# Loads through staging memory on SyncE's queue in an attention and low-rank feed-forward layer

### What does this kernel compute?

```python
qkv = einsum('btc,oc->bto', x, w_qkv)            # x: 8 x 2048 x 1024, w_qkv: 3072 x 1024
attn = where(causal, einsum('bhqd,bhkd->bhqk', q, k) * 64 ** -0.5, -inf)
a = clip(attn, -100, 100); e = exp(a - max(a))
p = e / (sum(e) + 1e-6) + 1e-8
p = p / sum(p)
y = einsum('bto,co->btc', einsum('bhqk,bhkd->bhqd', p, v), w_proj)
x = layernorm(x + y)
P = x @ U1                                        # 1024 x 256
Hd = gelu(P @ V1 + b1)                            # 256 x 4096
Q = Hd @ U2                                       # 4096 x 256
out = layernorm(x + Q @ V2 + b2)                  # 256 x 1024
```

### Which lines change?

x and the weights of pair 0 are loaded as fp32 on SyncE's queue and cast by VectorE, ScalarE and GpSimd. The weights of pairs 1 to 7, w_proj, U1 and the first quarter of V1 and U2 come in 70 loads of 256 KB through three staging buffers on the same queue, cast by GpSimd or, from load 42 on, every second one by ScalarE. The other three quarters of V1 and U2 stay on GpSimd's casting queue, behind the last exponential and the last transpose but one; V1 and U2 lie in memory by quarters. The residual loads move from ScalarE's queue to SyncE's. The ranks and two constants of the scheduler get new values. Cut to its core:

```diff
--- before.py
+++ after.py
@@ -122,6 +122,22 @@
 OUTS = ([("wp", t) for t in range(12)] + [("v2", t) for t in range(4)]
         + [("wp", t) for t in range(12, 16)] + [("v2", t) for t in range(4, 16)])
 OUT_NO = {s: n for n, s in enumerate(OUTS)}
+
+
+XCAST = ["dve", "act", "dve", "act", "pool", "dve", "act", "pool"]
+NSTG = 70
+
+
+def cast_by(k):
+
+    return "act" if k >= 42 and k % 2 == 0 else "pool"
+
+
+def cast_no(k):
+
+    if k < 42:
+        return k + 1
+    return (k - 42) // 2 + 1 + (42 if k % 2 else 0)
 
 
...
+    done = ("mm",) + unit_of(95) + (3,)
+    for k in range(NSTG):
+        after = [(("wc", k - 3), 0.1)] if k >= 3 else [(("xl", 7), 0.0)]
+        step("SP", "wl", ("wl", k), 0.65, after)
+        if k < 42:
+            last = ("mm", k // 6, ("q", "k", "v")[k % 6 // 2], 3, 3)
+        elif k < 58:
+            last = done
+        elif k < 62:
+            last = ("fill", NTT * 7, 0)
+        else:
+            last = ("exp", duo_last(66), 1)
+        step("ACT" if cast_by(k) == "act" else "POOL", "wc", ("wc", k), 0.75,
+             [(("wl", k), 2.2), (last, 0.1)])
 
     done = ("mm",) + unit_of(95) + (3,)
     step("DVE", "vsum", ("vsum",), 2.2, [(("ev",) + unit_of(95), 0.1)])
-    for q in range(13):
-        after = [(done, 0.1)]
-        if q == 4:
-            after.append((("fill", NTT * 7, 0), 0.1))
-        if q == 5:
-            after.append((("exp", duo_last(66), 1), 0.1))
...
+    for q in range(1, 4):
+        after = [(("turn", NPT - 2), 2.0), (("exp", NPT - 1, 1), 0.1)]
+        step("POOL", "load", ("vq", q), 1.8, after)
+        step("SW", "load", ("vql", q), 9.0, [(("vq", q), 2.0)])
...
+LEAD, PACE = 30, 0.078
+RANK = {"fill": -1.76, "av": 3.46, "cmm": -0.93, "out": 2.77, "u1": 5.66, "q": 3.54, "h": 1.63,
+        "mm": 0.13, "alpha": 1.17, "ot": 0.45, "tail": 4.05, "head": 3.85, "scan": 4.78,
+        "vsum": 0.81, "ev": 0.01, "qe": 3.28, "pb": 2.89, "exp": 5.65, "gelu": 0.05,
+        "xres": -1.18, "scale": 4.99, "wl": 1.31, "wc": 3.4, "load": 4.53, "w0l": 2.85,
+        "w0c": -0.66, "xl": 4.68, "xk": 3.54, "root": -2.98, "xc": 0.49, "y2": 1.28,
+        "vturn": 2.04, "turn": 4.06, "late": 0.98, "b2": 4.14}
...
@@ -402,7 +432,11 @@
     vT = at("vt", [128, T], BF16, 73728)
     V = [at(f"v{r}", [128, NTT * 128], BF16, 77824 + 4096 * r) for r in range(2)]
     W = [at(f"w{r}", [128, NCC * 128], BF16, 86016 + 2048 * r) for r in range(3)]
-    stg = [at(f"stg{r}", [128, 512], F32, 92160 + 2048 * r) for r in range(2)]
+    stg = [at(f"stg{r}", [128, 512], F32, (94208, 203264, 205312)[r]) for r in range(3)]
+    xs_at = [113664, 121856, 175616, 183808, 148480, 40960, 49152, 57344]
+    xs = [at(f"xs{k}", [128, 2048], F32, xs_at[k]) for k in range(8)]
+    ws_at = [131072, 135168, 139776]
+    ws = [at(f"ws{r}", [128, 1024], F32, ws_at[r]) for r in range(3)]
     S = [[at(f"s{r}{h}", [128, 17 * 128], F32, 96256 + 17408 * r + 8704 * h) for h in range(2)]
          for r in range(2)]
     P = [at(f"p{r}", [128, 17 * 256], BF16, 131072 + 8704 * r) for r in range(3)]
@@ -424,7 +458,8 @@
     rstd = at("rstd", [128, 32], F32, c0 + 960)
     half = at("half", [128, 1], F32, c0 + 1088)
     ones = at("ones", [128, 128], BF16, c0 + 1152)
-    H_bf = [at(f"hb{r}", [128, 512], BF16, 203264 + 1024 * r) for r in range(4)]
+    H_bf = [at(f"hb{r}", [128, 512], BF16, (112640, 130048, 173568, 174592)[r])
+            for r in range(4)]
     P_bf = [at(f"pb{r}", [128, 512], BF16, 207360 + 1024 * r) for r in range(2)]
     Q_bf = [at(f"qb{r}", [128, 512], BF16, 209408 + 1024 * r) for r in range(2)]
 
@@ -437,8 +472,7 @@
     yT = [at("yt0", [128, NCC * 512], BF16, 86016), at("yt1", [128, NCC * 512], BF16, 157184)]
     V2_bf = at("V2_bf", [128, 2 * D], BF16, 165376)
     b2b = at("b2b", [128, D], F32, 169472)
-    V1_bf = [at(f"V1{r}", [128, DFF], BF16, 96256 + 8192 * r) for r in range(2)]
-    U2_bf = at("U2_bf", [128, 32 * RK], BF16, 96256 + 17408)
+    VU = [at(f"vu{q}", [128, 4096], BF16, (96256, 104448, 113664, 121856)[q]) for q in range(4)]
 
     PSC = stack.enter_context(nc.psum_tensor("psc", [128, 3072], F32))
     PSO = stack.enter_context(nc.psum_tensor("pso", [128, 512], F32))
...
@@ -510,11 +561,11 @@
                 if part == 0 and m >= 1:
                     e.wait_ge(s_ev, m)
                 if p == 0 and n == 0 and part == 0:
-                    e.wait_ge(s_w[wi], 16)
+                    e.wait_ge(s_w0c, wi + 1)
                 if p > 0 and n == 0 and part % 2 == 0:
-                    e.wait_ge(s_wc, 6 * (p - 1) + 2 * wi + part // 2 + 1)
+                    wait_cast(e, 6 * (p - 1) + 2 * wi + part // 2)
                 if p == 0 and what == "q" and part % 2 == 0:
-                    e.wait_ge(s_x[2 * n + part // 2], 16)
+                    wait_x(e, 2 * n + part // 2)
                 for cc in (2 * part, 2 * part + 1):
                     mm = e.matmul(PSP[:, :], W[wi][:, 128 * cc:128 * cc + 128],
...
@@ -631,7 +682,8 @@
             elif kind == "u1":
                 n, rt = a
                 if rt == 0:
-                    e.wait_ge(s_u1w, 16)
+                    wait_cast(e, 60)
+                    wait_cast(e, 61)
                     for r in range(4):
                         e.wait_ge(s_ty[r], 16 * (n + 1))
...
+                    wait_cast(e, 69)
                 if f == 0:
                     e.wait_ge(s_pb, 2 * (n + 1))
+                if m in (8, 16, 24):
+                    e.wait_ge(s_vq[f // 8], 32)
                 if m >= 2:
                     e.wait_ge(s_hb, m - 1)
...
@@ -685,7 +739,11 @@
         e.memset(ones[:, :], 1.0).then_inc(s_cst, 1)
         e.memset(half[:, :], -0.5).then_inc(s_cst, 1)
         for _, kind, a in plan:
-            if kind == "scan":
+            if kind == "xk" and XCAST[a[0]] == "dve":
+                k = a[0]
+                e.wait_ge(s_x[k], 16)
+                e.tensor_copy(x_bf[:, 2048 * k:2048 * k + 2048], xs[k][:, :]).then_inc(s_xd, 1)
+            elif kind == "scan":
                 tau, c, h = a
                 i, d = TAUS[tau][1:3]
                 a0, w = pieces(i)[c]
@@ -769,7 +827,22 @@
 
     def act(e):
         for _, kind, a in plan:
-            if kind == "ev":
+            if kind == "xk" and XCAST[a[0]] == "act":
+                k = a[0]
+                e.wait_ge(s_x[k], 16)
+                e.activation(x_bf[:, 2048 * k:2048 * k + 2048], xs[k][:, :],
+                             AF.Copy).then_inc(s_xa, 1)
+            elif kind == "wc" and cast_by(a[0]) == "act":
+                k = a[0]
+                e.wait_ge(s_wl[k % 3], 16 * (k // 3 + 1))
+                if k == 42:
+                    e.wait_ge(s_mm, 96)
+                elif k == 58:
+                    e.wait_ge(s_fl, ITEM0[NTT * 7])
+                elif k == 62:
+                    e.wait_ge(s_ex, 2 * duo_last(66) + 2)
+                e.activation(stage_dst(k), stg[k % 3][:, :], AF.Copy).then_inc(s_wa, 1)
+            elif kind == "ev":
                 p, what, n = a
                 m = unit_no(p, what, n)
                 e.wait_ge(s_mm, m + 1)
...
-                k = a[0]
-                p, part, hf = k // 6 + 1, k % 6 // 2, k % 2
-                if k >= 2:
-                    e.wait_ge(s_wc, k - 1)
-                e.dma_start(out=stg[k % 2][:, :],
-                            in_=i_w[p, part, :, 512 * hf:512 * hf + 512]).then_inc(
-                                s_wl[k % 2], 16)
             elif kind == "exp":
                 tau, h = a
...
@@ -853,14 +911,42 @@
                 e.activation(Q_bf[rt][:, :], PSC[:, 1024 + 512 * rt:1536 + 512 * rt],
                              AF.Copy).then_inc(s_qb, 1)
 
-    def xload(e, k):
-        e.dma_start(out=x_bf[:, 2048 * k:2048 * k + 2048],
-                    in_=i_x[k // 2, :, 2048 * (k % 2):2048 * (k % 2) + 2048]).then_inc(s_x[k], 16)
-
-    wp3 = i_wp.rearrange("(c p) o -> p c o", p=128)
+    v13 = i_v1.rearrange("(r p) c -> p r c", p=128)
     u13 = i_u1.rearrange("(c p) r -> p c r", p=128)
     u23 = i_u2.rearrange("(f p) r -> p f r", p=128)
     v23 = i_v2.rearrange("(r p) o -> p r o", p=128)
+
+    def stage_dst(k):
+        if k < 42:
+            return W[k % 6 // 2][:, 512 * (k % 2):512 * (k % 2) + 512]
+        if k < 58:
+            return wp_bf[:, 512 * (k - 42):512 * (k - 42) + 512]
+        if k < 62:
+            return U1_bf[:, 512 * (k - 58):512 * (k - 58) + 512]
+        return VU[0][:, 512 * (k - 62):512 * (k - 62) + 512]
+
+    def stage_load(e, k):
+        out3 = stg[k % 3][:, :].rearrange("p (c o) -> p c o", c=2)
+        if k < 42:
+            e.dma_start(out=stg[k % 3][:, :],
+                        in_=i_w[k // 6 + 1, k % 6 // 2, :,
+                                512 * (k % 2):512 * (k % 2) + 512]).then_inc(s_wl[k % 3], 16)
+        elif k < 58:
+            c, hf = (k - 42) // 2, k % 2
+            e.dma_start(out=stg[k % 3][:, :],
+                        in_=i_wp[128 * c:128 * c + 128,
```

(163 more changed lines are left out.)

52 lines of the change are left out of this document (19 added, 33 removed).

### What does the profiler show before the change?

How to read it: one execution, slowest core, us unless ns; L and a number is a source line. 1 busy time by engine, 2 the same in 40 slices (tenths; PEclk the granted TensorE clock), 3 DMA queues, 4 the chain that set the end, 5 groups by cost and what they waited for, 6 DMA issues and landing times.

```text
span 823.5 us, 13921 instructions; the slowest of 8 cores (807.0 to 823.5 us)
## 1 busy us (share of the span) xinstructions
PE 621.4 (75%) x3728; PEld 248.1 (30%) x3728; DVE 516.9 (63%) x1151; ACT 461.0 (56%) x788; POOL 448.0 (54%) x427
## 2 busy tenths in 40 slices
PE   1786787887987978879879328752479789989883
PEld 0232333332332333333333113311134233333320
DVE  0377478886996977778969628970157737360606
ACT  0476568885996887677969418220211352546560
POOL 3256538765876776576767707963457733310202
PEclk9998899998999999899999757977589999999995
DMA  8989949999999998999999999899831103111102
GB/s 118 163 150 191 165 100 199 192 214 189 186 206 180 211 194 144 197 200 197 182 178 185 220 194 159 156 136 174 244 124 38 39 16 112 28 52 52 77 26 103
DMA packets 336220, 121.26 MB, mean 147 GB/s; under 512 B 318224, under 2 KB 323344, under 8 KB 336144
## 3 DMA queue, kind: packets, MB, share of 16 engines
q1 hardware_dynamic: 319072, 88.64, 61.2%
q0 software_dynamic: 8720, 12.32, 10.1%
q10 hardware_dynamic: 8352, 19.40, 8.0%
HBM read 44.58 MB, written 8.39 MB: 64 GB/s over the span
## 4 chain that ended last, share of the span: by engine, by line
PE 35%; SPq 23%; DMA 15%; issue 9%; DVE 6%; POOL 4%; ACT 4%; ACTq 2%; DVEq 0%; POOLq 0%
SPq L962 20%; DMA pt<-p 12%; PE psp L519 8%; PE psc L679 7%; PE psc L614 5%; PE psc L542 4%; PE pso L570 3%; POOL p L889 3%; PE psp L666 2%; PE pso L666 2%; DVE xt L749 2%; DVE s L700 2%; PE psc L626 2%; DMA x_bf<-xh 2%; ACT p L811 1%
## 5 line engine op out<-in xcount | busy, mean ns | idle before, releaser
L889 POOL TENSOR_SCALAR p<-p,alf 128x384 bf16<-128x384 bf16 (+15 forms) x256 | 296.7, 1175 | 174.9 <-DVE alf L709 174.1
L811 ACT ACTIVATE p<-s,macc 128x384 bf16<-128x384 f32 (+15 forms) x256 | 304.7, 1193 | 107.4 <-DVE s L700 66.3
L700 DVE TENSOR_SCALAR_CACHE_REDUCE s<-psc 128x1024 f32<-128x1024 f32 (+7 forms) x256 | 245.9, 984 | 84.7 <-PE psc L551 43.5
L519 PE MATMUL psp<-x_bf,w 128*128 128x512 bf16 x768 | 206.7, 403 | 34.2 <-DMA x_bf<-xh 14.7
L570 PE MATMUL pso<-pt,v 128*64 128x256 bf16 (+1 forms) x1152 | 92.6, 293 | 78.0 <-DMA pt<-p 71.5
L542 PE MATMUL psc<-kt,qo 64*128 64x512 bf16 (+3 forms) x640 | 98.0, 369 | 29.0 <-DVE s L700 22.2
L519 PEld LDWEIGHTS psp<-x_bf,w 128*128 128x128 bf16 x768 | 68.7, 102 | 125.9 <-issue 76.6
L700 DVE TENSOR_SCALAR_CACHE_REDUCE s<-psc,macc 128x128 f32<-128x128 f32 (+7 forms) x128 | 101.5, 810 | 6.4 <-PE psc L551 5.4
L749 DVE TENSOR_TENSOR xt<-psc,xt 128x1024 f32<-128x1024 f32 x28 | 34.2, 1220 | 102.5 <-PE psc L626 77.0
L570 PEld LDWEIGHTS pso<-pt,v 128*64 128x64 bf16 x1152 | 60.5, 117 | 117.1 <-issue 112.4
L938 POOL TENSOR_SCALAR va<-mv 128x1 f32<-128x1 f32 x32 | 13.2, 412 | 137.8 <-DVE mv L754 133.1
(11 more groups left out here) (60 smaller groups left out, 501.9 us busy)
## 6 DMA issues: line engine op xcount, KB each, us to landing
stg<-wh ACTq DMA_DIRECT2D x42, 256.0 KB, 5.0
xt<-xtok ACTq DMA_DIRECT2D x16, 512.0 KB, 11.4
out<-xt SPq DMA_DIRECT2D x16, 512.0 KB, 2.6
x_bf<-xh POOLq DMA_DIRECT2D x8, 512.0 KB, 20.1
U_bf<-U POOLq DMA_DIRECT2D x5, 512.0 KB, 15.1
pt<-p SPq DMA_TRANSPOSE x128, 5.8
wp_bf<-wpT POOLq DMA_DIRECT2D x4, 512.0 KB, 17.1
V<-V POOLq DMA_DIRECT2D x4, 512.0 KB, 11.5
```

Of the source, the lines that this page charges most:

```text
L519: mm = e.matmul(PSP[:, :], W[wi][:, 128 * cc:128 * cc + 128], x_bf[:, 4096 * n + 512 * cc:4096 * n + 512 * cc + 512], start=(cc == 0), sto ...
L700: e.tensor_scalar(S[d % 2][h][:, sc:sc + w], PSC[:, 512 * BANK[k]:512 * BANK[k] + w], -100.0, (BIG if c == 0 else macc[:, col:col + 1]), A ...
L811: e.activation(p4[:, 0:i + 1, h, :], s3[:, 0:i + 1, :], AF.Exp, scale=-1.0, bias=macc[:, col:col + 1], accum_out=ssum[:, col:col + 1]).the ...
L889: e.tensor_scalar(p4[:, 0:i + 1, h, :], p4[:, 0:i + 1, h, :], alf[:, col:col + 1], 1.0 / ACONST, ALU.mult, ALU.mult).then_inc(s_sl, 1)
```

### How long did it take before?

| | before |
|---|---|
| time, median of 3 runs | 827.4 us (824.05 to 832.47) |
| time of the profiled execution | 825.1 us |
| span of the slowest core in it | 823.5 us |
| spans of the 8 cores | 807.0 to 823.5 us |
| mean granted TensorE clock, per core | 0.903 to 0.92 |
| busy: TensorE / VectorE / ScalarE / GpSimd | 621.4 / 516.9 / 461.0 / 448.0 us |
| mean DMA rate | 147 GB/s |

### What did the forecast say?

The prediction took the DMA engines to bound attention, mostly through transposes of p. Its sum was 827.4 - 15 - 4 - 4 - 2 + 4 = about 806 us, range 786 to 829.

### Faster or slower?

Change in run time: -4.5%.

The changed kernel takes 791.1 us (median of 4 runs, 786.26 to 802.16) against 827.0 us before. The ratio is 0.9553, with a 95% interval of 0.951 to 0.9596: 4.5% faster. Some executions are slower, mostly with one die at a lower granted clock; the ratios leave these out, the medians in us do not.

A forecast was written before the change was run, and what follows sets the result against it.

The forecast's parts named there:

- Three quarters of V1 and U2 leave the last transposes: Near the end of attention: starting 3.15 MB behind the last transposes but one frees 22 us of engine time, counted 15.
- Spreading w_proj and U1 among the transposes: After the last QKV matmul: breaks up the 28.45 us wait for a transpose but leaves its bytes; counted 4 us faster.
- ScalarE loses 42 issues of about 1.3 us: On ScalarE: 42 issues of about 1.3 us go, few of them on the chain; counted 4 us faster.
- x plain on SyncE's queue: At the first x, landing in 12.38 us before: plain it lands sooner, but a cast follows; counted 2 us faster.
- 39 casts and the order of SyncE's queue: On SyncE's queue: 39 more casts, and loads waiting for casts hold back the transposes behind them; counted 4 us slower.
- my way to the other side: SyncE's queue: 97 more transfers and waits delay each pair's transposes 3 us, giving 830 us; slower by over 1%: 0.13.

### Why the time fell by 4.5%, and where the prediction was off

The forecast was 806 us, in a range of 786 to 829; 791.1 us lies in it. The kernel got 35.9 us faster, against 21 forecast. Three things make the gain, and they do not add up from their worth alone: the late quarters of V1 and U2, the new order of the instructions, and the new way of the loads. Most of it, 24.8 us by the medians of the cores, comes between the 120th of the 128 transposes of p and the last attention matmul, a stretch of 65.7 us before and of 40.9 us in the changed kernel.

**Main cause, first half: late quarters of V1 and U2, at an order and with loads that let them pay.** Four kernels give a square (ratios to the kernel before; in brackets the stretch from the 120th transpose to the last attention matmul):

| | V1 and U2 early | quarters 1 to 3 late |
|---|---|---|
| order and loads as before | 1 (65.7 us) | 1.0014 (58.8 us) |
| order and loads of the changed kernel | 0.9803 (63.0 us) | 0.9553 (40.9 us) |

The lower left cell is the changed kernel with its three late quarters loaded early again, behind the exponentials that V1 and U2 waited for before. Late quarters alone give nothing. On top of the rest of the change they give 2.5 points, about 21 us by the ratios and 14.9 us by the median times. With the quarters early the last transposes waited 12.40 and 18.69 us for the DMA engines, and 22.5 us more passed from the last QKV matmul to the last attention matmul. Up to some 3.4 us of that can be the issues of the quarters, which stood ahead of the last scaling of p in GpSimd's program. The rest of the change without the late quarters gives 2.0 points, about 16 us.

**Main cause, second half: the new order, and the loads on SyncE's queue at that order.** With late quarters, the changed kernel's order and all loads on their old queues and casting as before, the ratio is 0.9807 (0.9723 to 0.9891, two executions), 2.1 points or about 17 us better than late quarters alone; the third staging buffer and the places in memory are in this too. One thing that the order changes can be seen in the traces: in the kernel before and with late quarters alone 3 and 4 additions of b2 to finished tiles stand ahead of the last scaling of p on GpSimd, in the changed kernel none, on every core. What that is worth by itself no run shows. The new loads then give 2.5 points more, about 21 us. Put back one at a time they cost 0.9 points (residual issued by ScalarE), 0.8 (pair weights issued by ScalarE), 0.8 (w_proj and U1 cast in flight) and 0.1 (x cast in flight), 2.6 in sum; the first quarter of V1 and U2 was put back in none of them. The intervals of these ratios are 0.5 to 0.7 points either way, and each overlaps that of the changed kernel. In the profiled executions the median span of the cores was 778.3 to 781.9 us, against 783.8 in the changed kernel, so the traces show no loss for any of them. The 2.5 points are shown for the loads together, at an order that was made for the new loads, and not for any kind of load.

What the ranks give alone says little about this. In the kernel before they measured 1.0112. The order that they make there puts four additions of b2 and the issues of U2 ahead of the last scalings of p: GpSimd sat idle for b2 for 13.8 to 20.4 us, and the last transpose was issued 24.8 us later.

The steps of the prediction, one by one:

- *Three quarters of V1 and U2 leave the last transposes: 22 us of engine time, 15 on the chain.* At the changed kernel's order and loads this is the right size: 22.5 us in attention, 15 to 21 us in the total. What failed is that I took it as a term that stands by itself. In the kernel before, late quarters alone measured 823.5 us, a ratio of 1.0014: from the last QKV matmul to the last attention matmul 7.6 us were gained, and the part behind it lost 10.6.
- *Spreading w_proj and U1 among the transposes: 4.* Put back in one block they measured between 1.7 us faster by the medians and 0.8 points slower by the ratios; not separated from zero. The step's other half is borne out: the engine time for each MB read was the same on both queues in the kernel before, 3.4 us, and all queues together took 650 us of the 16 engines after the change against 653 before it. An 18.50 us wait for a transpose came back and the total stayed.
- *ScalarE loses 42 issues of about 1.3 us: 4.* The 1.3 us was misread: it is one piece of the chain, of the longest issue. All 42 in the kernel before (ns, shortest/median/longest):

```profile
L794 ACTq DMA_DIRECT2D stg<-wh x42: 334/335/2252, 44.1 to 388.8; - x42
```

  That is 19.3 us in all, and in 10.7 of them ScalarE was computing at the same time. With these issues back the kernel took 795.8 us, 0.8 points more, which is not separated from zero. I left out the residual's 16 issues, which leave ScalarE too; with those back it took 795.9 us, 0.9 points more, and is not separated either.
- *x plain on SyncE's queue: 2.* Casting it in flight again measured 0.1 points. The first x transfer landed in 11.73 us instead of 12.38, and a cast of 1.92 us follows.
- *39 casts and the order of SyncE's queue: 4 us slower.* The waits of SyncE's own queue in the changed kernel (line, releaser, us in total, times, longest):

```profile
SPq L1060 <- POOL p L977: 16.1, 11, 6.0
SPq L1059 <- PE pso L621: 9.7, 5, 2.2
...
SPq L542 <- POOL w L991: 3.4, 3, 2.3
...
SPq L542 <- POOL U_bf L991: 0.3, 1, 0.3
```

  It waited 3.7 us for casts in all, and less for p to be scaled than before (24.6 us then). What of the 3.7 us reached the time was not isolated; with it the loads still came out 21 us ahead. The fear behind my way to the other side, 830 us, comes true only where the order does not suit: with the old ranks 61.8 us of staged loads stood in one row behind attention, and the time was 870.0 us.
- *The ranks* had no term in my sum at all. At the new loads they decide between 870.0 and 791.1 us.

Taken one after another from the kernel before, the measured steps are by ratios: quarters late, 1 us slower (1.0014, no change beyond the interval); the changed kernel's order, with the third staging buffer, 17 us faster (to 0.9807); new loads, 21 us faster (to 0.9553); 37 us in all. My sum had 15, 0 and 6 (4 and 4 and 2, less 4) for them. On this path the quarters were sized 16 us too high and the loads 15 us too low, and the order, 17 us, was missing. So it is in part luck that the time fell into the range: two of these errors nearly cancel.

The DMA page of the Trainium skill ("DMA: Bandwidth & Descriptors", section "Issuing engines are not separate DMA queues") says that transfers issued by different engines end up on the same 16 DMA engines and interleave, and that spreading the issuing saves sequencer time only. The traces agree: w_proj and U1 on another queue left the time at 789.4 us, and total engine time was 650 us against 653.

What stays open: how the order's 17 us divide among 35 ranks and LEAD, which of the loads make their 21 us, and what an order fitted to the old loads and late quarters would give. That the last QKV matmul comes 13.6 us sooner is no saving of that size: the new order moves it ahead of 6 of the 256 exponentials, and at the 120th transpose the kernel is 2.5 us ahead.

### What carries over to other kernels?

Where one resource (here 16 DMA engines under a stream of transposes) bounds a stage, ask of every transfer in that stage whether it can start behind the last one that somebody waits for. Do not price such a move alone: here it was worth nothing in the kernel before and 15 to 21 us with the new order and loads, because what it saved in one stage was lost in the next. When loads move to another queue, run the scheduler's priorities anew before judging: the same loads measured 870.0 us and 791.1 us. And when an order is tried on another kernel, look at what now stands ahead of the urgent work: one wait for b2 kept GpSimd idle for 13.8 to 20.4 us ahead of the last transposes.

### What I had not expected of the hardware

- Casting transfers of 512 KB landed in 8.6 and 12.6 us (medians) where at most four of them and V2's were under way beside a few transposes. With all six and V2's issued at once beside 12 residual loads of 512 KB they took 35.4 and 43.2 us, and 34.0 and 43.5 us with the residual loads on ScalarE's queue. How much of it is their own number and how much the residual loads was not separated. The same page of the Trainium skill (section "Queues, rings and completion order") says that each DMA engine goes round the queues that have work, a packet at a time. The trace agrees: the residual loads landed after 10.2 to 29.4 us, while the casting transfers were still under way.
- Most issues are cheap and some are not: a pair weight's took ScalarE 0.34 us in the median and 2.25 us at the longest in the kernel before. With the late quarters alone, 12 residual issues behind the last transposes took 11.2 us, one of them 3.31 us, and no exponential or gelu ran meanwhile; before it was 6.6 us.
- Over the whole kernel the transposes' issues on SyncE did not grow although 97 more transfers went through that queue: their median was 3.27 us before and 3.12 us after, and the longest fell from 20.36 to 6.44 us.
